# Scaling of four matrix exponentials chosen from the norms of the generator and of its square

### Which function is being tuned?

```python
def _rotate(x, gens):                 # gens: 4 matrices of 256x256
    for i in range(NROT):
        x = x @ expm(gens[i])
    return x
nonabel = _rotate(_moe(xn, gate_w, gate_b, ew1, eb1, ew2, eb2), gens)
...
lim = np.sqrt(6.0 / (fan_in + fan_out))
gens_raw = uniform(key, (4, 256, 256), -lim, lim)
gens = 0.5 * (gens_raw - jnp.swapaxes(gens_raw, -1, -2))
```

### What was edited?

The square of each generator is made in layer 0's entry, unscaled: at four of its steps TensorE multiplies in place of the idle-time product that keeps it awake, ScalarE copies the square out of PSUM, and VectorE sums its rows' absolute values. GpSimd's reduction over partitions, now of two numbers, comes after its entry. VectorE makes the exponent from both maxima (4 parts the square's logarithm, 1 part the generator's, over 9), before `route`. ScalarE then scales the four squares and the four generators; the transposed generators are not scaled any more and are loaded earlier. The copies of the squares by VectorE and the four products after the entry are gone.

```diff
 # SyncE
+            load_x(1)
+            sp.dma_start(AT_, gens_t).then_inc(s_gens_t, 16)
-            for g in range(1, NGROUPS):
+            for g in range(2, NGROUPS):
                 load_x(g)
             sp.dma_start(ident2, identity2).then_inc(s_id2, 16)
-            sp.dma_start(AT_, gens_t).then_inc(s_gens_t, 16)
 # GpSimd, entry
-                    if l == 0 and st.k == 0:
-                        pool.wait_ge(s_norm, 3)
-                        nc.gpsimd.partition_all_reduce(small[:, 1:2], small[:, 0:1], P, RMAX).then_inc(s_allmax, 1)
 # GpSimd, after entry(0)
+            def largest_of_all():
+                pool.wait_ge(s_norm, NORM_STEPS)
+                nc.gpsimd.partition_all_reduce(small[:, 2:4], small[:, 0:2], P, RMAX).then_inc(s_allmax, 1)
 # ScalarE, entry
-                    g, turned = divmod(st.k - SCALE_AT, 2)
-                    if l == 0 and 0 <= g < GENS:
-                        act.wait_ge(s_norm, 8)
-                        if turned:
-                            act.wait_ge(s_gens_t, 16)
-                        w = (A_, AT_)[turned][:, g, :, :].rearrange("p k c -> p (k c)")
-                        nc.scalar.activation(w, w, ACT.Identity, scale=small_i[:, 3:4].bitcast(F32)).then_inc(s_scaled, 1)
+                    g, odd = divmod(st.k - SQUARE_AT - 1, 2)
+                    if l == 0 and not odd and 0 <= g < GENS:
+                        act.wait_ge(s_prod, g + 1)
+                        nc.scalar.copy(A2_[:, g, :, :].rearrange("p k c -> p (k c)"), ps[5][:, :]).then_inc(s_a2, 1)
 # ScalarE, after entry(0)
+            def scale_gens():
+                act.wait_ge(s_norm, NORM_STEPS + SCALE_STEPS)
+                for g in range(GENS):
+                    for v, at in ((A2_, 8), (A_, 7)):
+                        w = v[:, g, :, :].rearrange("p k c -> p (k c)")
+                        nc.scalar.activation(w, w, ACT.Identity, scale=small_i[:, at:at + 1].bitcast(F32)).then_inc(s_scaled, 1)
 # VectorE, entry
-                    if l == 0 and st.k == SCALE_AT - 2:
-                        scaling()
+                    if l == 0 and st.k in (SQUARE_AT + 5, SQUARE_AT + 9):
+                        half = (st.k - SQUARE_AT - 5) // 4
+                        norms(A2_, half, 4 + GENS * KC, s_a2, (half + 1) * GENS // 2)
+                    if l == 0 and st.k == SQUARE_AT + 10:
+                        largest_norms()
 # VectorE, scaling (five steps before, nine now)
+                n.then(V.tensor_scalar(small_i[:, 4:6], small[:, 2:4].bitcast(I32), 16, None, ALU.logical_shift_right))
+                n.then(V.scalar_tensor_tensor(t, e2, 4.0, e1, ALU.mult, ALU.add))
+                n.then(V.tensor_scalar(t, t, LOG_ONE * (9 - 5 * 127) + LOG_SLACK - 1.0, 9.0 * LOG_ONE, ALU.add, ALU.max))
+                n.then(V.tensor_scalar(t, t, 60 * 9.0 * LOG_ONE, 57.0, ALU.min, ALU.mult))
+                n.then(V.tensor_scalar(small_i[:, 1:2], t, 16, None, ALU.logical_shift_right))
...
 # VectorE, exponentials
-                for g in range(GENS):
-                    dve.wait_ge(s_prod, g + 1)
-                    steps.then(V.tensor_copy(m(A2_, g), ps[g][:, :]))
 # VectorE, order
             prepare()
-            largest_norm()
             entry(0)
+            scaling()
             exponentials(route(0))
 # TensorE, entry
-                    if l == 0:
+                    g, odd = divmod(st.k - SQUARE_AT, 2)
+                    if l == 0 and not odd and 0 <= g < GENS:
+                        pe.wait_ge(s_gens, 16)
+                        pe.wait_ge(s_gens_t, 16)
+                        if g:
+                            pe.wait_ge(s_a2, g)
+                        product(ps[5], AT_[:, g], A_[:, g]).then_inc(s_prod, 1)
+                    elif l == 0:
                         keep_awake(1)
 # TensorE, exponentials
-                for g in range(GENS):
-                    pe.wait_ge(s_scaled, 2 * g + 2)
-                    product(ps[g], AT_[:, g], A_[:, g]).then_inc(s_prod, 1)
                 rank(0)
                 for g in range(GENS):
-                    pe.wait_ge(s_poly, g + 1)
+                    pe.wait_ge(s_scaled, 2 * g + 1)
                     ...
                     turned(ps[4 + g], A2_[:, g]).then_inc(s_tr, 1)
                 ...
                 turns = pe.value_load(small_i[0:1, 1:2], min_val=1, max_val=100)
                 with pe.Fori(0, turns) as i:
                     ...
```

More of the change, by code:

```diff
@@ L210, in two_layers @@
         small = sb("small", [P, 32])
-        small_i = sb("small_i", [P, 4], I32)
+        small_i = sb("small_i", [P, 12], I32)
         row_sum = sb("row_sum", [P, 2])
@@ L348, in two_layers @@
         s_weff = sem("weff_added")
+        s_a2 = sem("square_of_gens_copied")
         s_norm = sem("norm_steps")
@@ L432, in two_layers @@
         BOTH_STEP = 7
-        SCALE_AT = 5
+        SQUARE_AT = 6
+        NORM_STEPS = 6
+        SCALE_STEPS = 9
+        LOG_ONE = 128.0
+        LOG_SLACK = 5 * 12.0 + 1
         EARLY = EXPERTS[0]
@@ L597, in entry @@
                 unrolled(NT, q, step)
+            def largest_of_all():
+                pool.wait_ge(s_norm, NORM_STEPS)
+                nc.gpsimd.partition_all_reduce(small[:, 2:4], small[:, 0:2], P, RMAX).then_inc(s_allmax, 1)
             def low_terms():
                 pool.wait_ge(s_id2, 16)
-                pool.wait_ge(s_poly, 3 * GENS)
+                pool.wait_ge(s_poly, 2 * GENS)
                 low = Chain(pool, s_low, 3 * GENS)
@@ L646, in _ @@
             entry(0)
+            largest_of_all()
             low_terms()
@@ L797, in _ @@
             entry(0)
+            scale_gens()
             route_exp(0)
@@ L833, in prepare @@
                     if b in (B // 2 - 1, B - 2):
-                        norms(b // (B // 2))
+                        norms(A_, b // (B // 2), 4, s_gens, 16)
                 dve.wait_ge(s_rows, 16)
@@ L989, in queues, with norms, largest_norms @@
                 assert ch.k == ROUTE_STEPS[l], ch.k
-            def norms(half):
-                dve.wait_ge(s_gens, 16)
+            def norms(v, half, at, loaded, value):
+                dve.wait_ge(loaded, value)
                 n = GENS // 2
-                V.tensor_reduce(small[:, 4 + half * n * KC:4 + (half + 1) * n * KC],
-                                A_[:, half * n:(half + 1) * n].rearrange("p g k c -> p (g k) c"), AX.X, ALU.add,
+                V.tensor_reduce(small[:, at + half * n * KC:at + (half + 1) * n * KC],
+                                v[:, half * n:(half + 1) * n].rearrange("p g k c -> p (g k) c"), AX.X, ALU.add,
                                 apply_absolute_value=True).then_inc(s_norm, 1)
-            def largest_norm():
-                dve.wait_ge(s_norm, 2)
-                V.tensor_reduce(small[:, 0:1], small[:, 4:4 + GENS * KC], AX.X, ALU.max).then_inc(s_norm, 1)
+            def largest_norms():
+                dve.wait_ge(s_norm, 4)
+                for power in range(2):
+                    at = 4 + power * GENS * KC
+                    V.tensor_reduce(small[:, power:power + 1], small[:, at:at + GENS * KC], AX.X, ALU.max).then_inc(s_norm, 1)
             def scaling():
@@ L1008, in scaling @@
                 n.start(0)
[L1009 to L1014, removed]
+                n.k = NORM_STEPS
+                e1, e2, t, s1, s2 = (small_i[:, a:a + 1] for a in (4, 5, 0, 2, 3))
+                n.then(V.tensor_scalar(small_i[:, 4:6], small[:, 2:4].bitcast(I32), 16, None, ALU.logical_shift_right))
[3 more added lines that the diff above has]
+                n.then(V.tensor_scalar(small_i[:, 1:2], t, 16, None, ALU.logical_shift_right))
+                n.did(V.tensor_scalar(s1, small_i[:, 1:2], -1.0, 127.0, ALU.mult, ALU.add))
+                n.then(V.tensor_scalar(s2, small_i[:, 1:2], -2.0, 127.0, ALU.mult, ALU.add))
+                n.did(V.tensor_scalar(small_i[:, 7:8], s1, 23, None, ALU.logical_shift_left))
+                n.did(V.tensor_scalar(small_i[:, 8:9], s2, 23, None, ALU.logical_shift_left))
+                assert n.k == NORM_STEPS + SCALE_STEPS
             def exponentials(routing):
@@ L1313, in exponentials @@
                 for g in range(GENS):
-                    pe.wait_ge(s_poly, GENS + g + 1)
+                    pe.wait_ge(s_poly, g + 1)
                     pe.wait_ge(s_trc, g + 1)
@@ L1317, in exponentials @@
                 for g in range(GENS):
-                    pe.wait_ge(s_poly, 4 * GENS + 2 * g + 1)
+                    pe.wait_ge(s_poly, 3 * GENS + 2 * g + 1)
                     turned(ps[4 + g], PU_[:, g]).then_inc(s_tr, 1)
                 for g in range(GENS):
-                    pe.wait_ge(s_poly, 4 * GENS + 2 * g + 2)
+                    pe.wait_ge(s_poly, 3 * GENS + 2 * g + 2)
                     pe.wait_ge(s_trc, GENS + g + 1)
@@ L1324, in exponentials @@
                 for g in range(GENS):
-                    pe.wait_ge(s_poly, 6 * GENS + g + 1)
+                    pe.wait_ge(s_poly, 5 * GENS + g + 1)
```

### What did one profiled run look like?

The page is one execution under the profiler, slowest core; times in us unless marked ns, Lnnn a source line. Parts: engine busy times, 40 slices in busy tenths (PEclk is TensorE's granted clock), DMA queues, the critical chain, the costliest instruction groups (busy, mean ns, idle before and its releaser), DMA issues.

```text
span 877.9 us, 12085 instructions
## 1 busy us (share of the span) xinstructions
PE 763.4 (87%) x3192; PEld 544.6 (62%) x3193; DVE 316.8 (36%) x861; ACT 190.8 (22%) x416; POOL 192.2 (22%) x247
## 2 busy tenths in 40 slices
PE   7798736899999999199998998939999999999368
PEld 5677625667677674067667875526766767775246
DVE  5689402222222222032337767202333333330043
ACT  1432102233333321011222643010111111112010
POOL 0656670040000007600000332740000000005700
PEclk9899986999999999689999989979999999999779
DMA  9997140332112116950002034221212211212311
GB/s 320 414 326 277 67 142 30 135 135 66 60 66 66 60 49 197 332 237 0 0 0 96 1 137 175 100 81 30 66 60 66 66 60 66 66 47 85 108 60 48
DMA packets 58460, 96.47 MB, mean 110 GB/s; under 512 B 6720, under 2 KB 49344, under 8 KB 54976
## 3 DMA queue, kind: packets, MB, share of 16 engines
q1 hardware_dynamic: 52288, 79.34, 25.7%
q0 software_dynamic: 6144, 16.79, 6.0%
HBM read 61.50 MB, written 34.60 MB: 109 GB/s over the span
## 4 chain that ended last, share of the span: by engine, by line
PE 75%; issue 9%; another core or an unknown queue 8%; DVE 5%; DMA 1%; ACT 1%; POOL 0%; SPq 0%; DVEq 0%; ACTq 0%
PE ps L1392 17%; PE ps L1369 16%; PE ps L1431 12%; PE ps L1419 9%; PE ps L1199 9%; PE ps L1292 4%; PE ps L1255 3%; DVE units L1025 2%; PE ps L1269 2%; PE ps L1234 1%; PE ps L1205 1%; DMA z_all<-queue 1%; PE ps L1348 1%; PE ps L1216 0%
## 5 line engine op out<-in xcount | busy, mean ns | idle before, releaser
L1431 PE MATMUL ps<-units,ring 128*128 128x256 f32 x512 | 123.0, 402 | 54.5 <-issue 19.1
L1369 PE MATMUL ps<-units,ring 128*128 x336 | 158.4, 594 | 1.3 <-issue 0.4
L1392 PE MATMUL ps<-units,ring 128*128 x672 | 158.8, 380 | 0.4 <-issue 0.4
L1431 PEld LDWEIGHTS ps<-units,ring 128*128 128x128 f32 x512 | 102.9, 203 | 76.9 <-issue 24.8
L1392 PEld LDWEIGHTS ps<-units,ring 128*128 128x128 f32 x672 | 121.3, 190 | 13.8 <-issue 0.7
L1419 PE MATMUL ps<-znt,units 128*128 (+1 forms) x256 | 114.4, 603 | 5.8 <-issue 4.1
L642 POOL DMA_INDIRECT z_all<-answer,pos_i x32 | 30.5, 952 | 358.6 <-DMA answer<-ring 349.5
L1369 PEld LDWEIGHTS ps<-units,ring 128*128 128x128 f32 x336 | 63.4, 190 | 46.6 <-issue 42.6
L1419 PEld LDWEIGHTS ps<-znt,units 128*128 128x128 f32 x256 | 48.9, 193 | 66.8 <-issue 65.1
L617 POOL DMA_INDIRECT queue<-z_all,pos_i x64 | 63.0, 985 | 44.5 <-DVE table L988 25.6
L1292 PE MATMUL ps<-units 128*128 128x256 f32 x248 | 59.4, 397 | 11.1 <-ACT units L743 6.6
(11 more groups left out here) (149 smaller groups left out, 745.9 us busy)
## 6 DMA issues: line engine op xcount, KB each, us to landing
units<-in_units SPq DMA_DIRECT2D x24, 1024.0 KB, 9.8
z_all<-queue SPq DMA_DIRECT2D x84, 128.0 KB
answer<-ring SPq DMA_DIRECT2D x84, 128.0 KB, 1.7
queue<-ring SPq DMA_DIRECT2D x1, 5888.0 KB, 27.4
queue<-ring SPq DMA_DIRECT2D x1, 4864.0 KB, 34.3
units<-in_x_cols SPq DMA_DIRECT2D x4, 512.0 KB, 8.7
res<-in_x_rows SPq DMA_DIRECT2D x4, 512.0 KB, 9.0
units<-in_w1c SPq DMA_DIRECT2D x4, 512.0 KB, 6.5
```

The lines of the kernel that those rows point to most:

```text
L1369: i = mm(ps[2 + s][:, :], q_col[:, s, k, :], flat[:, bass.ds(at + k * HID, HID)], start=(k == 0), stop=(k == KC - 1))
L1392: i = mm(ps[6 + s][:, 0:D], q_hidc[:, s, c, :], flat[:, bass.ds(at + W2_AT + c * D, D)], start=(c == 0), stop=(c == HC - 1))
L1431: m = mm(ps[6 + j % 2][:, 0:D], hid_col[:, c, j * P:(j + 1) * P], units[:, u, at:at + D], start=(c == 0), stop=(c == 2 * HC - 1))
```

### How fast was the old version?

| | |
|---|---|
| timed runs | 791.27 us (789.89 to 792.49) |
| profiled execution: span | 877.9 us |
| TensorE busy | 763.4 us (87%) |
| VectorE, ScalarE, GpSimd busy | 316.8, 190.8, 192.2 us |
| chain that ended last | TensorE 75%, "issue" 9%, "another core or an unknown queue" 8%, VectorE 5% |
| TensorE busy from 60 to 130 us | 49.09 of 70 us |
| TensorE busy from 130 to 205 us | 62.45 of 75 us |

### What was expected?

After layer 0's entry, a VectorE chain, then squaring rounds and GpSimd's scatter side by side, were taken to bound the kernel. From 791 us, some 8 us gained on the path less 4 us delay gave 787 us, range 777 to 797.

### Did it help?

The edit cost 0.67% of the run time.

The changed kernel takes 797.21 us (median of 7 runs, 795.16 to 798.29) beside 791.27 us (787.02 to 793.48) for the kernel before on the same chip: 1.0067 times as long, 95% interval 1.0043 to 1.0091. It is 5.9 us slower.

What follows compares the result with a forecast made beforehand.

Steps and rivals of the forecast that it cites:

- The rounds: Squaring rounds after layer 0's entry: two instead of four, 9.7 us each, 19 us of work gone, some 8 us on the path.
- The idle of 33 us: VectorE's idle of 33.46 us before the second squaring round: kept in full, the change brings 15 us; gone, nothing.
- The delay of the scatter: Reduction, nine scaling steps and eight ScalarE scalings between entry and polynomials: polynomials and scatter start about 4 us later.
- The entry: Squares in layer 0's entry cost about 8 us, given back because GpSimd's reduction no longer holds up its first tiles.
- The other side: Without the idle, the scatter alone sets the routed tiles' start, 4 to 6 us later: 796 us; chance of slower 0.32.

### Why was the prediction wrong?

The forecast was 787 us, faster than the kernel before; the changed kernel took 797.2 us, 5.9 us slower. The main cause: GpSimd's reduction over partitions came to stand between the entry and the polynomials, so that the scatter of the rows started 5.7 us later (99.65 us in place of 93.91), and the scatter sets the start of the routed tiles. Four GpSimd operations whose result is not used, 6.2 us in all, put ahead of the scatter in the kernel before gave 796.6 us, the same loss; and the change with that maximum made on TensorE and VectorE in place of GpSimd took 791.5 us, the loss gone.

- **The rounds.** That the new rule needs two squaring rounds in place of four was right: the trace shows two. Each is 8.7 us, not 9.7: the 9.7 us ran to the last products, which wait 0.83 us more for ScalarE. That this is worth 8 us on the path was the step that failed ("A part of it, some 8 us on the path, less 4 us, makes the likeliest case 787 us"). It is worth nothing there, so that of a gain of 8 us less a delay of 4 us only the delay was left: the kernel before with two rounds alone took 789.9 us, 0.9982 of its time (0.9958 to 1.0006). The rounds run on TensorE, VectorE and ScalarE while GpSimd issues 32 indirect DMAs, and the routed tiles wait for both.
- **The idle of 33 us.** The 8 us were a guess between two readings of an idle of 33.46 us in VectorE's squaring loop. The prediction did notice that the profiled span lay 87 us above the timed runs, yet kept a part of the idle as real. A second profile of the same kernel, with a span of 790.8 us, has 2.78 us at that place, and the four rounds end at 136.5 us, beside the first queue load at 136.15 us. In an execution without that idle, squaring and scatter were already even.
- **The delay of the scatter.** Put at about 4 us, 5.7 us in the profile of the change. The parts were the right ones: VectorE waits 7.15 us for the reduction, its nine scaling steps take 1.3 us, and it waits 0.56 us for the eight scalings; the copies of the squares that are gone had taken 3.3 us. That the reduction keeps its 10 us when it is moved was right too (9 to 11 us of idle at it in four profiles). Each profile is one execution. In three others with this reduction behind the entry (with four rounds, or with one more reduction) the scatter started about 3.3 to 4 us later than before, counted from the end of the entry. So 4 us was about right, 5.7 us is the largest of four, and how large the delay is in the median of the timed runs stays open.
- **The entry.** The squares were to cost about 8 us in the entry, given back by taking the reduction out of it. That balance held as a whole, and neither half was measured alone: the entry's last VectorE step is at 59.8 us before and at 59.9 us after, with the squares in it and the reduction out of it. That is as close as single executions tell: in four profiles with the old entry the polynomials start at 66.0 to 69.0 us.
- **The other side.** The sentence on how the time could end slower (the scatter alone sets the start of the routed tiles, 796 us) is what happened, to 1.2 us. All slower outcomes together had been given 0.32.

What the change lacked was the order around it. With the maximum off GpSimd and the routing positions worked out ahead of the polynomials, the scatter starts first and the rounds run beside it; then two rounds in place of four are worth 13.6 us (782.6 against 796.2 us). With GpSimd kept quiet while VectorE works on the positions, the kernel takes 775.4 us, 0.9806 of the kernel before (0.9774 to 0.9838).

### What carries over to other kernels?

Before a row of a profile is priced, hold the profile's span against the timed runs: where it is 11% longer, its longest idle may not be in the time at all, and a second profile costs little. Where two tails run side by side to one start, shortening one is worth only its lead over the other, and whatever is put ahead of both is paid in full. So look first for what starts the longer tail, here the order of VectorE's work before the scatter.

### What did the runs show of the hardware?

- A reduction over partitions on GpSimd, between other operations of its own, cost 7 to 11 us in which no instruction shows: 7.23 us ahead of it as the first work behind a few memsets, 9.42 us ahead of it after the entry. Directly behind another one it took 0.44 us. In the kernel before, where GpSimd first waited 14.15 us for VectorE's norms, the idle came behind the reduction: 9.35 us, of which 7.0 us after the next input was ready, at 17.68 us:

```profile
17.49 0.19 ACT L681 ACTIVATION_READ_ACCUMULATOR ring<-ring,neg_mean 128x1 f32 x1
```

- Short VectorE operations are held by GpSimd's operations with two input tensors: 128x96 additions took 1.27 and 1.31 us beside such additions, 0.26 us without. The Trainium skill, SBUF — State Buffer, section SBUF: two separate sides, calls the ports that the two engines share an exclusive lock for a whole instruction. For GpSimd's additions the trace agrees: each ended about 0.1 us after the GpSimd operation. For its operations with one input tensor it does not: in the kernel before, the same additions took 0.26 us in the middle of one of 1.50 us:

```profile
86.54 1.50 POOL L606 TENSOR_SCALAR ring<-units 128x512 f32<-128x512 f32 x1
87.51 0.26 DVE L974 TENSOR_TENSOR units<-units,small_e 128x96 f32<-128x96 f32 x1
```

- In stretches in which TensorE waited, its granted clock was lower. The window of 100 to 145 us (busy time of PE, PEld, DVE, ACT and POOL, the granted clock, DMA share, GB/s) of the kernel before in its second profile, of the changed kernel, and of the changed kernel with the maximum made without GpSimd:

```profile
100.00:145.00 45.00, 41.23 (x215) 34.21 (x214) 13.14 (x19) 11.60 (x22) 26.78 (x29) 1.00 0.42 144
100.00:145.00 45.00, 25.09 (x131) 21.68 (x129) 8.45 (x13) 6.64 (x13) 31.14 (x33) 0.80 0.34 117
100.00:145.00 45.00, 26.13 (x121) 19.83 (x119) 7.25 (x11) 7.02 (x13) 26.06 (x28) 0.77 0.44 150
```

  A granted clock of 1.00 is 2.4 GHz and one of 0.50 is 1.2 GHz, so the means of 0.80 and 0.77 hold stretches at the lower one. The clock is not what made the change's loss: the third kernel ran at the same clock as the second (means of the whole execution 0.963 to 0.969 and 0.961 to 0.967 in their runs, 0.980 to 0.989 in those of the kernel before) and took 791.5 us, the time of the kernel before. From the first polynomial to the first scatter the three need 25.9, 25.8 and 25.8 us.
